# A strided convolution with k-means, a Gaussian mixture and bilinear upsampling: unrolled slots, rows blended on GpSimd, the k-means products summed during the first image

### What does this kernel compute?

```python
# layer 0: sx is the input, 256 groups of two channels
x = conv(sx, w_down, stride 2, padding 1, groups=256)        # (8, 256, 64, 64)
xx = x[0].reshape(256, 4096)
xs = (xx - min over pixels) / (max - min)
labels = kmeans(xs, K=8, 10 iterations)                      # of channels, first image only
slabel = labels renamed by the spread of their cluster means
v5 = mean of x over the channels of each cluster             # (8, 8, 64, 64)
mu, var = two-component mixture of v5's pixels, 10 iterations # per image
y = sigmoid(mu ordered by var, weighted by w_conv)
pre_up = (1 + y[slabel]) * x
l0 = bilinear_x2(repeat(pre_up, 2 over channels) * w_up) + sx
# layer 1
z = relu6(w_guide @ mean over pixels of l0)
z = relu6(batchnorm(w_fuse @ z))
out = l0 + z
```

### What does the change do?

Every loop is unrolled into slots n = -16 to 127: slot n puts out step n, convolves step n + 32 and runs one part of a mixture. `conv` becomes a ring of strips.

- Taps: in the first two images, where nothing is put out, VectorE makes four of the nine taps into `acc`, and TensorE makes five and adds `acc` with one more product. From slot 0 on TensorE makes all nine: six before the mixture's sums and the widening, three behind.
- Rows: GpSimd blends the rows for the next slot (`row_blend`); TensorE transposes eight pairs of blended rows and multiplies each by one constant matrix. `interp` is gone.
- K-means: while the first image is convolved, its strips, less a pivot per channel, are transposed and their products summed; minimum and maximum are taken per strip. The normalisation is applied to the sums. Four steps of the second image are convolved between the k-means iterations, in place of two ahead of them.
- Transfers: three residual buffers, and the two `xin` buffers as well in the last slots; ScalarE copies the halo row and issues the input loads; the sync engine issues residual loads and stores.

```diff
-        conv = sb("conv", [P, 2, TILES * PX + WC])
-        xres = sb("xres", [P, 2, 2, XR, W])
-        interp = sb("interp", [P, XR, W])
+        conv = sb("conv", [P, TILES, RING * CN])
+        xres = sb("xres", [P, 3, 2, XR, W])
+        acc = sb("acc", [P, TILES, 2, CN])
+        rows = sb("rows", [P, CR, 2, WC])
+DVE_TAPS = ((1, 1), (1, 2), (2, 1), (2, 2))
+PE_TAPS = ((0, 1), (0, 2), (1, 0), (2, 0), (0, 0))
 # sync engine
+            for n in range(LAST):
+                for i in range(2):
+                    store(n, i)
...
+                if n >= 1:
+                    news = 3 if n == TAIL - 1 else 1
+                    for o in range(ahead, min(ahead + news, LAST)):
+                        for i in range(2):
+                            r = res_of[o]
+                            if res_use[o] > 1:
+                                sp.wait_ge(stored[r][i], 16 * (res_use[o] - 1))
+                            load_residual(o, i)
 # GpSimd
-                    pool.tensor_tensor(
-                        interp[:, :, :],
-                        cst[:, ds(C_COEF + XR * (2 * u + h), XR)].unsqueeze(2).to_broadcast([P, XR, W]),
-                        cst[:, C_U:C_U + W].unsqueeze(1).to_broadcast([P, XR, W]),
-                        ALU.mult).then_inc(interp_ready, 1)
+            def row_blend(o):
...
+                pool.tensor_tensor(rdiff[:, 1:CR, :], own[:, 1:CR, :], own[:, 0:CR - 1, :], ALU.subtract)
...
+                for par in range(2):
+                    pool.tensor_tensor(rows[:, :, par, :], rdiff[:, par:par + CR, :],
+                                       cst[:, at + par:at + XR:2].unsqueeze(2).to_broadcast([P, CR, WC]),
+                                       ALU.mult)
+                pool.drain()
+                pool.tensor_tensor(rows[:, :, :, :], rows[:, :, :, :],
+                                   own.unsqueeze(2).to_broadcast([P, CR, 2, WC]), ALU.add)
 # ScalarE
+            def next_input(g):
+                b, s, t = place(g)
+                if s < S - 1:
+                    act.activation(xin[:, t, :, 0, :], xin[:, t, :, XR, :], ACT.Copy)
...
+                act.drain().then_inc(halo, 1)
+                if g + 2 < LAST:
+                    act.wait_ge(halo, g + 1)
+                    load(g + 2)
 # TensorE, one slot
+                if n >= 0:
+                    turn_rows(n)
...
+                if len(steps):
+                    conv_taps(steps[0], ALL_TAPS if alone else PE_TAPS, 0, 4)
+                if iterates:
+                    block_sums(EM_ITERS * b + k - 2)
+                if len(steps):
+                    conv_taps(steps[0], ALL_TAPS if alone else PE_TAPS, 4, 6 if alone else 5)
+                if iterates:
+                    mixture_sums(EM_ITERS * b + k - 2)
...
+                if n >= 0:
+                    widen(n)
+                if len(steps) and alone:
+                    conv_taps(steps[0], ALL_TAPS, 6, len(ALL_TAPS))
+                elif len(steps):
+                    add_dve_taps(steps[0])
 # TensorE, first image
+                for g in range(STEPS):
+                    s, t = g // 2, g % 2
+                    q = 4 * (s - 1) + 2 * t
+                    if s >= 1:
+                        turn(q)
+                        turn(q + 1)
+                    conv_taps(g, PE_TAPS, 0, len(PE_TAPS))
+                    if s >= 1:
+                        gram_product(q)
+                        gram_product(q + 1)
+                    add_dve_taps(g)
 # VectorE, minimum and maximum of a strip
+                dve.tensor_reduce(lo_part[:, t, s:s + 1], conv_strip(g), AX.X, ALU.min)
+                dve.tensor_reduce(hi_part[:, t, s:s + 1], conv_strip(g), AX.X, ALU.max)
```

More of the change, by code:

```diff
@@ L97, in shape_constants @@
         u[x1[w], w] += fx[w]
-    c[:, C_U:C_U + W] = np.concatenate([u, u])
+    c[:WC, C_U:C_U + W] = u
+    c[WC:, C_U + W:C_U + 2 * W] = u
     y0, _, fy = coords(HC, H)
     for y in range(H):
[L102 to L110, removed]
+        near = y // 2
+        if y0[y] == near:
+            assert y % 2 == 1 or fy[y] == 0
+            c[:, C_COEF + y] = fy[y]
+        else:
+            assert y0[y] == near - 1 and y % 2 == 0
+            c[:, C_COEF + y] = fy[y] - np.float32(1)
     for k, ch in enumerate(np.round(np.linspace(0.0, TILES * P - 1.0, K)).astype(np.int64)):
@@ L287, in runs @@
[L287 to L301, removed]
@@ L306, in build, with place @@
[L306 to L317, removed]
+        def place(step):
+            return step // STEPS, step // 2 % S, step % 2
@@ new lines, in strip_at, with conv_strip, conv_steps @@
+        def strip_at(b, s):
+            return (S * b + s) % RING
+        def conv_strip(step):
+            b, s, t = place(step)
+            at = strip_at(b, s) * CN
+            return conv[:, t, at:at + CN]
+        KM_STEPS = 4
+        FREE = LEAD - STEPS - KM_STEPS
+        def conv_steps(n):
+            if n >= 0:
+                return range(n + LEAD, min(n + LEAD, LAST - 1) + 1)
+            k = n + STEPS
+            first = STEPS + KM_STEPS
+            return range(first + FREE * k // STEPS, first + FREE * (k + 1) // STEPS)
@@ new lines, in split_count, with mixture_of, conv_sum, tap_input @@
+        def split_count(step):
+            return step if step < STEPS else step - KM_STEPS
+        def mixture_of(n):
+            return n // STEPS + 1, n % STEPS
+        def conv_sum(step):
+            bank = PS_CONV if step >= LEAD or step % 2 == 0 else PS_UP
+            return ps[:, bank, :]
+        def tap_input(t, i, ky, kx):
+            r = slice(ky, ky + XR - 1, 2)
+            return xin[:, t, i, r, 1:W - 2:2] if kx == 0 else xin[:, t, i, r, kx - 1:W:2]
+        TAIL = LAST - LEAD
@@ L360, in _ @@
-            load(0, 0, 1, 1)
             for tile, src in ((wc[:, :, :].rearrange("c k n -> c (k n)"), w_conv), (wu[:, :, :], w_up),
-                              (wg[:, :, :], w_guide), (wgx[:, :, :], w_guide_x), (wf[:, :, :], w_fuse), (bnp[:, :, :], bn)):
+                              (wg[:, :, :], w_guide), (wgx[:, :, :], w_guide_x), (wf[:, :, :], w_fuse),
+                              (bnp[:, :, :], bn)):
                 sp.dma_start(tile, src).then_inc(setup_in, 16)
[L365 to L377, removed]
-                        for i in range(2):
[L379 to L393, removed]
-                    for h in range(2):
-                        step(t, U - 1, h, *((0, t + 1, 0) if t + 1 < TILES else (1, 0, 0)))
@@ L409, in _, with load_residual, store @@
-            stage_body(B + 1, False, True, more_out=False)
-            for h in range(2):
-                for i in range(2):
-                    sp.wait_ge(stored[h][i], 16 * B * STEPS // 2)
+            def load_residual(o, i):
+                b, s, t = place(o)
+                sp.dma_start(residual(o, i).rearrange("c r w -> c (r w)"), xv[b, t, :, i, s, :]) \
+                    .then_inc(xres_in[res_of[o]][i], 16)
+            def store(o, i):
+                b, s, t = place(o)
+                sp.wait_ge(result[i], o + 1)
+                sp.dma_start(ov[b, t, :, i, s, :], residual(o, i).rearrange("c r w -> c (r w)")) \
+                    .then_inc(stored[res_of[o]][i], 16)
@@ L414, in _ @@
+            for r in range(RES):
+                for i in range(2):
+                    sp.wait_ge(stored[r][i], 16 * res_of.count(r))
         @block.gpsimd
@@ L511, in _, with load @@
+            for n in range(-STEPS, LAST):
+                b, k = mixture_of(n)
+                if b < B and 2 <= k < 2 + EM_ITERS:
+                    em_coefficients(b, k - 2)
+                if n == -1:
+                    pool.wait_ge(tables_in, 16 * TABLE_DMAS)
+                if -1 <= n < LAST - 1:
+                    row_blend(n + 1)
         @block.scalar
         def _(act):
-            for free in free_from_start["scalar"]:
-                act.sem_inc(free)
+            def load(g):
+                b, s, t = place(g)
+                act.dma_start(xin[:, t, :, 1:XR + 1, :].rearrange("c i r w -> c i (r w)"),
+                              xn[b, t, :, :, s, :]).then_inc(x_in[t], 16)
@@ L515, in _ @@
+            load(0)
+            load(1)
             act.wait_ge(tables_in, 16 * TABLE_DMAS)
             diagonals(act, 1)
-            def k_means():
-                def copy_round(q):
-                    for h in range(2):
-                        act.wait_ge(km_t[h], q + 1)
-                        if not (isinstance(q, int) and q == 0):
-                            act.wait_ge(km_g[h], q)
-                        act.activation(xnormT[:, h, :], ps[:, PS_T + h, 0:TILES * P], ACT.Copy) \
-                            .then_inc(km_c[h], 1)
-                copy_round(0)
-                with act.Fori(1, CHUNKS // 2) as q:
-                    copy_round(q)
@@ new lines, in _, with half, conv_taps @@
+            pe.wait_ge(pads_ready, 1)
+            def half(g, i):
```

(184 more changed lines are left out.)

771 lines of the change are left out of this document (309 added, 462 removed).

### What did one profiled run look like?

One profiled execution on the slowest core, in us unless ns is written; L12 is line 12 of the kernel. 1 busy time (PEld: TensorE's weight loads), 2 busy tenths in 40 slices (PEclk: granted clock), 3 DMA queues, 4 the chain that ended last, 5 costly groups with the idle time before them and its releaser, 6 DMA issues.

```text
span 2688.4 us, 36469 instructions
## 1 busy us (share of the span) xinstructions
PE 2231.1 (83%) x10521; PEld 1302.9 (48%) x10521; DVE 1263.0 (47%) x3232; ACT 1318.3 (49%) x1710; POOL 704.0 (26%) x841
## 2 busy tenths in 40 slices
PE   8985789988998889888998899888998898555454
PEld 3355534444554446444654446444654456444443
DVE  0064333266436553555355552655355644676443
ACT  5540134455555655555565554655555544433433
POOL 0000011233223322323232232322232323333332
PEclk9995688999999998999898888988898988777777
DMA  6611044699989999899999988997798887677898
GB/s 256 262 74 51 32 157 187 255 356 343 357 336 347 349 345 366 329 346 345 354 357 351 351 333 333 355 360 316 316 358 342 339 341 285 279 294 290 321 335 322
DMA packets 109815, 808.00 MB, mean 301 GB/s; under 512 B 10881, under 2 KB 10881, under 8 KB 11393
## 3 DMA queue, kind: packets, MB, share of 16 engines
q1 hardware_dynamic: 109696, 806.59, 78.6%
HBM read 538.12 MB, written 268.44 MB: 300 GB/s over the span
## 4 chain that ended last, share of the span: by engine, by line
PE 40%; DMA 26%; issue 16%; DVE 9%; DVEq 3%; SPq 2%; POOL 2%; POOLq 1%; ACT 1%; ACTq 1%
DMA out<-xres 24%; PE ps L623 21%; PE ps L816 10%; DVE xres L1174 4%; PE ps L634 4%; DVEq L1178 2%; PE ps L775 2%; DMA xres<-x 1%; DVE prod L844 1%; PE ps L766 1%; SPq L380 1%; POOL interp L470 1%; DVE odds L857 1%; PE ps L739 1%; POOLq L462 1%
## 5 line engine op out<-in xcount | busy, mean ns | idle before, releaser
L623 PE MATMUL ps<-xin,taps 128*64 128x512 f32 (+1 forms) x4608 | 1164.1, 656 | 11.3 <-DMA xin<-x 11.3
L1174 DVE SCALAR_TENSOR_TENSOR xres<-ps,scale,xres 128x1024 f32<-128x1024 f32 (+2 forms) x768 | 675.0, 924 | 351.6 <-PE ps L816 204.7
L816 PE MATMUL ps<-interp,pairs 128*128 128x256 f32 (+1 forms) x2304 | 572.4, 411 | 164.1 <-DVE xres L1174 103.3
L623 PEld LDWEIGHTS ps<-xin,taps 128*64 128x64 f32 x4608 | 342.1, 143 | 670.4 <-issue 665.7
L470 POOL TENSOR_TENSOR interp<-cst 128x2048 f32<-128x2048 f32 x128 | 462.4, 3613 | 714.7 <-PE ps L816 712.5
L560 ACT ACTIVATE xres<-xres,shift 128x2048 f32<-128x2048 f32 x256 | 505.1, 1998 | 281.6 <-DMA xres<-x 281.2
L816 PEld LDWEIGHTS ps<-interp,pairs 128*128 128x128 f32 x2304 | 477.8, 221 | 244.9 <-issue 164.3
L565 ACT ACTIVATE junk<-xin 128x2048 bf16<-128x2048 f32 x256 | 487.9, 1906 | 25.6 <-issue 18.3
L441 POOL TENSOR_TENSOR coef<-mu,ivar 128x16 f32<-128x16 f32 x80 | 17.8, 223 | 979.3 <-DVEq L862 979.3
L549 ACT ACTIVATE resp<-logp 128x32 f32<-128x32 f32 x160 | 28.0, 222 | 416.1 <-DVEq L1047 416.1
L775 PE MATMUL ps<-resp,feat 128*128 128x16 f32 x640 | 96.1, 284 | 119.8 <-DVEq L1056 119.6
(11 more groups left out here) (168 smaller groups left out, 1287.2 us busy)
## 6 DMA issues: line engine op xcount, KB each, us to landing
xin<-x SPq DMA_DIRECT2D x128, 2048.0 KB, 10.3
xres<-x SPq DMA_DIRECT2D x256, 1024.0 KB, 6.6
out<-xres SPq DMA_DIRECT2D x256, 1024.0 KB, 10.4
cst<-consts SPq DMA_DIRECT2D x1, 412.0 KB, 3.0
wg<-w_guide SPq DMA_DIRECT2D x1, 256.0 KB, 12.2
wgx<-w_guide_x SPq DMA_DIRECT2D x1, 256.0 KB, 11.5
wf<-w_fuse SPq DMA_DIRECT2D x1, 256.0 KB, 11.2
wd<-w_down SPq DMA_DIRECT2D x1, 18.0 KB, 3.1
```

The lines of the kernel that those rows point to most:

```text
L623: mm = pe.matmul(half[:, :, 1:] if kx == 0 else half, taps[:, 2 * t + i, n, :], tap_input(h, i, ky, kx), start=n == 0, stop=n == len(TAPS) ...
L816: mm = pe.matmul(ps[:, PS_UP + pos // 4, (pos % 4) * W:(pos % 4 + n) * W], pairs[:, m, :], interp[:, pos:pos + n, :].rearrange("c r w -> c ...
L1174: m = dve.scalar_tensor_tensor(dst, up[:, pos * W:(pos + r1 - r0) * W], sc, dst, ALU.mult, ALU.add)
```

### How fast was the old version?

| | before |
|---|---|
| median of three runs | 2708.01 us |
| span of the profiled execution | 2688.4 us |
| PE busy | 2231.1 us (83%) |
| DVE busy | 1263.0 us (47%) |
| ACT busy | 1318.3 us (49%) |
| POOL busy | 704.0 us (26%) |
| read / written in HBM | 538.12 MB / 268.44 MB |
| mean rate over the span | 301 GB/s |
| chain that ended last | PE 40%, DMA 26%, issue 16%, DVE 9% |

### What happened to the run time?

The edit saved 5.0% of the run time.

The kernel takes 2568.38 us, the median of four runs (2567.58 to 2569.42), where the kernel before took 2709.76 us beside it. The ratio is 0.9499, with a 95% interval of 0.9451 to 0.9548: 141 us less. The profiled execution's span is 2566.1 us, 122.3 us under the 2688.4 of the profile before, which is near the shortest of that kernel's runs (2685.93 to 2717.92).

A forecast was written before the change was run, and what follows sets the result against it. Bound differs by stage: DMA and TensorE, each 90% busy, in 96 steps; k-means set-up in the head; mixture, then chained stores, in the last 32. Gains of 44, 40 and 25 us, 109 in all, gave 2600 us, range 2500 to 2700.

The forecast's parts named there:

- The middle: 96 steps that read a strip and a residual and write a result: 1745 us to 1701, 44 us less.
- from 346 to 355 GB/s: Rate in the 96 steps for moving 604 MB, with DMA and TensorE both near their ends.
- the third buffer: In the 96 steps, lets a residual be read while an older result is still being stored; no size of its own.
- one transpose: In the 96 steps, one of nine transposes leaves TensorE; no size of its own.
- The head: Between the first image and the mixture: about 64 us leave the path, some come back, 40 us net.
- 64 us of set-up for the k-means: Leaves the path after the first image: minimum and maximum, 8.7 us each, and 32 chunks of ScalarE copies, 46 us.
- gave 24 back: Against the 64 us: last four chunks, product-matrix correction and VectorE taps in the second image's mixture, leaving 40 us net.
- the taps on VectorE: Inside the mixture chain of the second image, counted among what comes back; no size of their own.
- The last 32 slots: Last 32 steps, 134 MB left: about 443 us become 418, 25 us less.
- The first half: Of the last 32 steps: still paced by the mixture, from 282 GB/s to 300.
- The second half: Of the last 32 steps: five residual buffers break the chain of stores one behind another, from 328 GB/s to 345.
- The strongest way to the other side: In the 96 steps, late input loads make TensorE wait some 2 us more each, 190 us: 2790 us; slower 0.10.

### Why was the prediction right in its total, and wrong in two of its three parts?

The prediction was 2600 us, 109 us less than before, from three terms: 44 us in the slots that convolve and put out, 40 in the head (all that comes before them), 25 in the last 32 slots, which only put out. Measured were 2568.38 us, 141 less by the medians and 122 by the two profiled executions. By these profiles the three parts gained 61, 48 and 13 us. The total is partly luck: two terms were too small and one too large.

**The main cause.** Two things carry the gain: eight pairs of rows to transpose and widen in place of nine, and more than two residual buffers. With a ninth pair put back alone the kernel took 2628.82 us against 2568.38, 55 us of it in the six images that hold most of the run; with two residual buffers alone it took 2674.96 us, 66 us of it in the last image and 23 in the six. With both undone it took 2725.73 us, 1.2% longer than the kernel before beside it: the head still gained 42 us, and the stretch of the last mixture lost 62.

**The middle, predicted 44 us, measured 61.** The step that failed is the reason, not the size. The prediction called the DMA and TensorE both near their ends and raised the rate from 346 to 355 GB/s, crediting the third buffer; of the nine pairs it counted one transpose and left out the ninth widening product that goes with it. The rate did come to 351, but mostly as a result: the stretch went from 1749.5 to 1688.2 us while TensorE's busy time went from 1572.9 to 1521.1, and with a ninth pair back the same slots were longer by what TensorE had more to do, at a DMA share of 0.85. The third buffer has a part, 23 us. TensorE's idle time stayed near 170 us only because two changes in it cancel: a wait of 74 us for ScalarE, ahead of the ninth transpose, went, and the wait for VectorE's part of the mixture grew by 52. No run parts these two. A rate that the kernel reached is not a limit.

**The head, predicted 40 us, measured 48.** The size was near by luck. The prediction took off 64 us of set-up for the k-means (17 for minimum and maximum, 46 for the loop over 32 chunks) and gave 24 back. But 16.8 of the 46 were the loop's wait for the minimum and maximum, so 17 us were counted twice, and the whole set-up had been 53.8 us. It went to 19.2, and the first image took 6.8 us longer, a net 28. The other 20 came in the k-means iterations (11) and in the stretch behind them (9), where the prediction had no gain; what made those was not tried. What was not weighed, too, is that the products then share the first image's time: with the products summed behind the first image, the first mixture was done only 16 us later, since the image itself ended 16.6 us earlier. And the prediction named the taps on VectorE only as a cost. They pay for the overlap: with all nine taps on TensorE the first image took 189.8 us in place of 150.7. The cost that was forecast, in the mixture of the second image's stage, is there too, 14 us.

**The last 32 slots, predicted 25 us, measured 13, as a loss of 49 and a gain of 62.** The first half was put at 300 GB/s, on the ground that the mixture paces it. It does, and the change made its chain longer: in the slots without convolution the kernel before widened the rows ahead of the mixture's sums, and the kernel after widens behind them, as in all its slots. That cost 41 us, as the run with the widening put first there showed (2524.34 us in all). The half moved 262 GB/s. The second half was put at 345 GB/s; it moved 418. The mechanism, stores one behind another on two buffers, was right, and the size of what it had held back was not: with two buffers alone put back the last image took 235.3 us in place of 169.4, at 321 GB/s.

**The strongest way to the other side**, TensorE waiting 2 us a slot for input loads issued late, did not happen: in the six images TensorE stood idle 12.6 us in all ahead of the taps, 2.5 of them for an input load.

**What stays open.** With both main causes undone the six images took 11 us longer than in the profile of before, and whole runs of the kernel before differ by more than that. In these slots VectorE's operations are held up by GpSimd's blending (told in the last part); how much of TensorE's longer wait for VectorE this makes was not tried. The kernel with all nine taps on TensorE in the first two images gained 18 us in the same six images, whose slots are alike in both. From output to output, 16 us of them are three slots, two of 23 us and one of 21, where the pattern of the other images has 16.9, and that kernel has 16.9 there in every image. Why was not settled.

### What carries over to other kernels?

Divide the stage by instructions that both traces have, and set the change of the busiest engine's time beside the change of the stage. When they agree, suspect that engine, however busy the DMA looks, and test it by giving the engine work back. Look also at what its idle time waits for: a sum that does not move can hide two changes that cancel. Count the work that an edit takes off such an engine through the whole chain, the product as well as the transpose. Before adding up busy and idle times of a step, see whether its first wait is already in the sum. And choose the order of work anew for stages where a filler (here a convolution) is gone: the kernel before had its own order there, and one order for all slots cost 41 us.

### What did the runs show of the hardware?

A rate that holds for 1,700 us need not be a ceiling. The six images, with three streams, moved 343 GB/s before and 351 after, which looked like the limit, but the last image, with buffers for five strips, moved 418 GB/s over its whole stretch, and 420 to 433 in all but the last of 40 slices of it, by one core alone. The Trainium skill, page "HBM Reference", section "Specifications (TRN2)", gives about 425 GB/s for a core that streams alone and about 358, its share, when both cores of its pair stream; the trace, of one core alone, agrees with the first.

GpSimd's blending stops VectorE's operations rather than slowing them in proportion. In the six images the sum of two 128x32 halves of a tile in SBUF went from 193 to 1388 ns in the mean, and to 1907 in the median, with the same shapes; the reciprocal next to it, with one input, stayed at 353. The two kernels' groups, after and before:

```profile
L783 DVE TENSOR_TENSOR esum<-resp 128x32 f32<-128x32 f32 x60 | 83.3, 1388 | 26.6 <-ACT resp L506 26.6
```

```profile
L844 DVE TENSOR_TENSOR esum<-resp 128x32 f32<-128x32 f32 x60 | 11.6, 193 | 26.8 <-ACT resp L549 26.8
```

One place in the kernel after (start, us, engine, line, operation) shows it beside the blend:

```profile
836.44 2.35 POOL L416 TENSOR_TENSOR rows<-rows,conv 128x1024 f32<-128x1024 f32 x1
```

```profile
836.93 1.91 DVE L783 TENSOR_TENSOR esum<-resp 128x32 f32<-128x32 f32 x1 [0.44 <-ACT resp L506]
838.91 0.35 DVE L800 RECIPROCAL esum<-esum 128x32 f32<-128x32 f32 x1
```

The blend ends at 838.79 and the sum at 838.84. In all 60 places the sum ends 46 to 51 ns behind an instruction of GpSimd. The reduction `odds`, with one input, shows the other side. It runs wholly inside such an instruction in 30 of the 60 and takes 686 ns in the mean there and outside. In the last mixture it does so in every iteration, and the two-input `lsum` behind it waits for the blend's end:

```profile
2189.90 2.60 POOL L416 TENSOR_TENSOR rows<-rows,conv 128x1024 f32<-128x1024 f32 x1
2190.38 0.69 DVE L796 TENSOR_REDUCE odds<-prod 128x32 f32<-128x512 f32 x1
2191.15 1.39 DVE L783 TENSOR_TENSOR lsum<-lterm,logs 128x18 f32<-128x18 f32 x1
```

The Trainium skill, page "SBUF — State Buffer", section "Who interferes with whom", says that an instruction of VectorE with two inputs in SBUF contends with one of GpSimd that reads SBUF, that the one which comes first keeps the shared port to its end, and that a reduction does not contend; the trace agrees, with the reduction `odds` at 686 ns in both kernels. One input is not always safe, though: `logp`, a tile and one scalar per partition, went from 242 to 627 ns in the mean in the six images.
